# Routing of a soft mixture of experts: logits from raw rows, token softmax in halves, its denominators applied behind the up products

**Profiler page.** How to read it: one execution, slowest core, us unless ns; L and a number is a source line. 1 busy time by engine, 2 the same in 40 slices (tenths; PEclk the granted TensorE clock), 3 DMA queues, 4 the chain that set the end, 5 groups by cost and what they waited for, 6 DMA issues and landing times. The chain is left out here.

```text
span 356.5 us, 6301 instructions; the slowest of 8 cores (350.9 to 356.5 us)
## 1 busy us (share of the span) xinstructions
PE 300.0 (84%) x2544; PEld 185.5 (52%) x2544; DVE 199.6 (56%) x319; ACT 126.5 (35%) x292; POOL 86.7 (24%) x70
## 2 busy tenths in 40 slices
PE   0899999947787988999789999999999948769983
PEld 1774478623433546888566345444444424646562
DVE  4999966999999999999855211111211201010113
ACT  1111154789999779687234000010000000000013
POOL 1000123025789986766511000000000000000000
PEclk9999999965999999999998999999999989998998
DMA  7999601999997261533690599999999999999970
GB/s 189 331 329 219 146 2 24 356 317 345 332 352 266 71 247 50 158 109 99 208 353 23 175 307 321 340 340 345 338 342 335 347 349 340 311 309 343 347 262 26
DMA packets 13221, 89.13 MB, mean 250 GB/s; under 512 B 1724, under 2 KB 2492, under 8 KB 4808
## 3 DMA queue, kind: packets, MB, share of 16 engines
q1 hardware_dynamic: 13036, 88.62, 76.1%
q10 hardware_dynamic: 156, 0.11, 0.1%
HBM read 88.49 MB, written 0.24 MB: 249 GB/s over the span
## 5 line engine op out<-in xcount | busy, mean ns | idle before, releaser
L1235 DVE TENSOR_TENSOR_SCAN late_slots<-late_slots,psum 128x864 f32<-128x864 f32 x32 | 62.3, 1951 | 1.4 <-PE psum L740 0.3
L1684 ACT ACTIVATE mix_flat<-psum 128x192 f32<-128x192 f32 x16 | 5.3, 331 | 139.2 <-PE psum L1624 139.2
L1728 DVE TENSOR_TENSOR mix_flat<-psum,owner 128x288 f32<-128x288 f32 x16 | 7.3, 457 | 77.1 <-PE psum L1632 77.1
L979 ACT ACTIVATE late_slots<-late_slots,behind_slots 128x280 f32<-128x280 f32 x96 | 43.6, 521 | 13.0 <-DVE late_slots L1235 9.4
L1098 POOL TENSOR_TENSOR late_slots<-late_slots 128x864 f32<-128x864 f32 x17 | 34.3, 2018 | 14.3 <-DVE late_slots L1235 12.9
L749 PE MATMUL psum<-late_slots,ident 128*128 128x432 f32 x68 | 30.4, 571 | 4.3 <-POOL late_slots L1098 4.2
L1328 PE MATMUL psum<-early_slots,xs_flat 128*16 128x384 f32 x252 | 32.7, 506 | 0.0
L1624 PE MATMUL psum<-early_slots,rows 128*32 128x192 f32 x504 | 27.5, 344 | 5.7 <-DMA early_slots<-in_experts 5.7
L1710 DVE COPY rows<-psum 128x384 f32<-128x384 f32 x16 | 8.9, 558 | 41.3 <-PE psum L1328 36.9
L1102 POOL TENSOR_TENSOR late_slots<-late_slots 128x864 f32<-128x864 f32 x14 | 28.2, 2022 | 12.2 <-DVE late_slots L1235 12.2
L1214 DVE TENSOR_TENSOR psum<-late_slots,psum 128x864 f32<-128x864 f32 x28 | 29.7, 1061 | 2.2 <-PE psum L694 0.7
(11 more groups left out here) (240 smaller groups left out, 451.0 us busy)
## 6 DMA issues: line engine op xcount, KB each, us to landing
early_slots<-in_experts SPq DMA_DIRECT2D x42, 1152.0 KB, 29.3
late_slots<-in_experts SPq DMA_DIRECT2D x11, 1152.0 KB, 24.8
middle_slot<-in_experts SPq DMA_DIRECT2D x6, 1152.0 KB, 28.8
early_slots<-in_x_rest SPq DMA_DIRECT2D x3, 1512.0 KB, 18.8
w_slot<-in_experts SPq DMA_DIRECT2D x2, 1152.0 KB, 36.4
late_slots<-c_kept SPq DMA_DIRECT2D x5, 432.0 KB, 4.2
late_slots<-in_experts SPq DMA_DIRECT2D x2, 768.0 KB, 37.3
early_slots<-in_x_rest SPq DMA_DIRECT2D x2, 756.0 KB, 18.7
```

Source lines behind the costliest of these rows:

```text
L979: last = nc.scalar.activation(images(chunk(mem.decay[u % DECAYS], k))[:, :, live], images(chunk(mem.dt[d], c))[:, :, live], ACT.Exp, scale ...
L1235: nc.vector.tensor_tensor_scan(tile[:, order], mem.decay[u % DECAYS][:, order], in_psum(u)[:, order], 0.0, ALU.mult, ALU.add).then_inc(sca ...
```

**Old kernel.**

- time: 360.26 us, median of 3
- profiled execution's own time: 358.35 us
- its span on the slowest core: 356.5 us
- PE busy: 300.0 us, 84%
- DVE busy: 199.6 us, 56%
- ACT busy: 126.5 us, 35%
- DMA: 89.13 MB, mean 250 GB/s
- chain that ended last: PE 28%, DMA into the early slots 11%, queue 3%, ACT 1%

**Reference program.**

```python
xn = _l2norm(x, axis=2)                      # x: h behind the layernorm
phin = scale * _l2norm(phi, axis=0)
logits = einsum('bmd,dnp->bmnp', xn, phin)
d = softmax(logits, axis=1)                  # over the tokens of an image
c = softmax(logits over the experts, axis=-1)
xs = einsum('bmd,bmnp->bnpd', xn, d)
h = gelu(einsum('bnpd,ndh->bnph', xs, w1) + b1)
ys = einsum('bnph,nhd->bnpd', h, w2) + b2
y = einsum('bnpd,bmnp->bmd', ys, c)
# and then: h = layernorm(h + y)
```

**Change tried.** The rows of x + mixer are copied to SBUF by ACT as they are done, the statistics read the copy, and the raw rows are turned (`turn_raw`). The columns of `phin` are centred, so that raw rows give the logits up to the factor `norm`. The logits with tokens on partitions are made first, scaled by `norm`, and turned for the other softmax, which runs in two halves and isn't divided; its reciprocal denominators are spread to the rows of the up products by a small product (`factor`), and the copy of the up products multiplies by them. POOL makes the normalised rows `xn`. The normalisation of h is left to `expert_stage`, in place in PSUM, as are the transposes of c. Idle transposes: none at the stage's start, 6, 2 and 3 around the turned exponentials, and two between each dispatch product's block and the next. Removed lines stand in the kernel above; longer runs of them are left out here.

```diff
...
-HOLD_LAID = 3
+HOLD_LAID, HOLD_SOFTMAX, HOLD_BETWEEN = 3, (6, 2, 3), 2
...
                 for half in range(2):
-                    nc.vector.scalar_tensor_tensor(mem.phin[:, half], mem.phi.rearrange("p (a n) -> p a n", a=2)[:, half],
-                                                   mem.phi_scale, mem.phi_n2, ALU.mult, ALU.mult)
+                    centred = nc.vector.scalar_tensor_tensor(mem.phin[:, half], bank(mem, 5, EXPERTS, DH), -1.0 / D,
+                                                             mem.phi.rearrange("p (a n) -> p a n", a=2)[:, half], ALU.mult, ALU.add)
+                chain.settle(ve, centred)
+                for half in range(2):
+                    nc.vector.scalar_tensor_tensor(mem.phin[:, half], mem.phin[:, half], mem.phi_scale, mem.phi_n2, ALU.mult, ALU.mult)
...
+                for half in range(2):
+                    last = nc.tensor.matmul(bank(mem, 5, EXPERTS, DH), mem.ones[0:DH, 0:DH],
+                                            mem.phi[:, half * EXPERTS:(half + 1) * EXPERTS], start=half == 0, stop=half == 1)
                 last.then_inc(phi_sums, 1)
...
+                for a in range(2):
+                    pe.wait_ge(turn_kept, 2 + a)
+                    turn_raw(nc, mem, a).then_inc(turn_made, 1)
...
+                for a in range(2):
+                    act.wait_ge(out_made, a + 1)
+                    nc.scalar.activation(mem.raw[:, 2 * a:2 * a + 2, :], bank(mem, a, 2 * D, BLK).rearrange("p (i d) -> p i d", i=2),
+                                         ACT.Copy).then_inc(turn_kept, 1)
+                act.wait_ge(turn_made, 3)
+                nc.scalar.activation(mem.rawT[0], raw_turned(mem, 0), ACT.Copy)
...
-                row_stats(nc, mem, ve, out_psum, out_made, 1)
+                row_stats(nc, mem, ve, lambda i: mem.raw[:, i, :], turn_kept, 2)
 SUM_BANK = 0
+TURN_RAW_BANK = 2
+def turn_raw(nc, mem, a):
+    for half in range(2):
+        for i in (2 * a, 2 * a + 1):
+            last = nc.tensor.transpose(bank(mem, TURN_RAW_BANK + a, BLK, DH, (2 * half + i - 2 * a) * BLK), mem.raw[:, i, half * DH:(half + 1) * DH],
+                                       mem.ident[0:BLK, 0:BLK])
+    return last
+def raw_turned(mem, a):
+    return bank(mem, TURN_RAW_BANK + a, T, DH).rearrange("p (h t) -> p h t", h=2)
...
+                "chain var std norm_made rawT_kept lc_made lc_scaled xn_made lT_made tok_shift tok_exp tok_summed slot_shift "
+                "slot_exp d_turned d_masked late_masked mask_made xs_zeroed weighed factor_made xs_made").split()))
+        lT_psum = [bank(mem, k, 2 * BLK, EXPERTS) for k in (4, 6)]
+        lc_psum = [bank(mem, k, 2 * EXPERTS, BLK).rearrange("p (i n) -> p i n", i=2) for k in (5, 7)]
+        d_psum = [bank(mem, k, 2 * EXPERTS, BLK) for k in (5, 7)]
         d_split = [x.rearrange("p (a n e) -> p a e n", a=2, e=2) for x in d_psum]
-        c_psum = bank(mem, C_TURNED_BANK, T, EXPERTS)
+        factor_psum = bank(mem, 7, FOURS)
...
+                step.settle(pool, nc.gpsimd.memset(mem.factor, 0.0))
+                pool.wait_ge(norm_made, 1)
+                for i in range(NBLK):
+                    nc.gpsimd.tensor_scalar(mem.xn[:, i, :], mem.raw[:, i, :], mem.moments[:, i, 0:1], mem.norm[:, i:i + 1],
+                                            ALU.subtract, ALU.mult).then_inc(xn_made, 1)
+                    pool.wait_ge(xn_made, i + 1)
+                pool.wait_ge(lT_made, 2)
+                for part in (slice(0, 2 * T), slice(3 * T + NBLK * EXPERTS, XS_COLS)):
+                    nc.gpsimd.memset(mem.xs_flat[:, part], 0.0).then_inc(xs_zeroed, 1)
+                pool.wait_ge(xs_zeroed, 2)
+                pool.wait_ge(tok_summed, 1)
+                pool.wait_ge(slot_shift, 1)
+                pool.wait_ge(d_turned, 2)
+                nc.gpsimd.memset(mem.xs_flat[:, 2 * T:3 * T + NBLK * EXPERTS], 0.0).then_inc(xs_zeroed, 1)
             @block.vector
             def _(ve):
                 chain = Tally(chain_sem)
                 layernorm_scale(nc, mem, ve, chain, var_ready)
                 ve.wait_ge(std_ready, 1)
                 chain.settle(ve, nc.vector.scalar_tensor_tensor(mem.norm, mem.rstd, 1e-12, mem.norm, ALU.mult, ALU.max))
...
+                nc.vector.reciprocal(mem.norm, mem.norm).then_inc(norm_made, 1)
+                ve.wait_ge(norm_made, 1)
+                for a in range(2):
+                    blocks = slice(2 * a, 2 * a + 2)
+                    ve.wait_ge(lc_made, a + 1)
+                    nc.vector.tensor_tensor(mem.lc[:, blocks], lc_psum[a],
+                                            mem.norm[:, blocks].unsqueeze(2).broadcast_to([BLK, 2, EXPERTS]), ALU.mult).then_inc(lc_scaled, 1)
+                def over_tokens(a):
+                    return mem.tok_stat[:, 4 * a:4 * a + 4].unsqueeze(2).broadcast_to([EXPERTS, 4, M])
+                for a in range(2):
+                    lT = lT_psum[a].rearrange("p (b t) -> p b t", t=M)
+                    eT = mem.eT[:, 2 * a * BLK:2 * (a + 1) * BLK].rearrange("p (b t) -> p b t", t=M)
+                    ve.wait_ge(lT_made, a + 1)
+                    chain.settle(ve, nc.vector.tensor_reduce(mem.tok_stat[:, 4 * a:4 * a + 4], lT, AX.X, ALU.max))
+                    nc.vector.tensor_tensor(eT, lT, over_tokens(a), ALU.subtract).then_inc(tok_shift, 1)
                 over_slots = mem.slot_stat.unsqueeze(2).broadcast_to([BLK, NBLK, EXPERTS])
...
+                ve.wait_ge(mask_made, 3)
+                ve.wait_ge(xn_made, NBLK)
                 ve.wait_ge(d_turned, 1)
-                ve.wait_ge(mask_made, 7)
                 for a in range(2):
                     for i in range(2):
                         step = nc.vector.tensor_scalar(mem.d_pair[:, a, :, i, :], d_split[0][:, a], mem.mask[:, i:i + 1], None, ALU.mult)
                     step.then_inc(d_masked, 1)
...
+                ve.wait_ge(tok_exp, 2)
+                ve.wait_ge(tok_shift, 2)
+                peaks = chain.add(nc.vector.tensor_reduce(mem.slot_stat, mem.lc, AX.X, ALU.max))
+                sums_at = chain.add(nc.vector.tensor_reduce(mem.tok_stat, mem.eT.rearrange("p (b t) -> p b t", t=M), AX.X, ALU.add))
+                ve.wait_ge(chain.sem, peaks)
+                nc.vector.tensor_tensor(mem.c_soft, mem.lc, over_slots, ALU.subtract).then_inc(slot_shift, 1)
+                ve.wait_ge(chain.sem, sums_at)
+                nc.vector.reciprocal(mem.tok_stat, mem.tok_stat).then_inc(tok_summed, 1)
+                cells = mem.ident[0:EXPERTS, 0:EXPERTS]
+                nc.vector.tensor_reduce(mem.of_four, cells.rearrange("p (g r) -> p g r", r=4), AX.X, ALU.add)
+                chain.settle(ve, nc.vector.tensor_reduce(mem.in_four, cells.rearrange("p (g r) -> p r g", r=4), AX.X, ALU.add))
+                ve.wait_ge(tok_summed, 1)
+                ve.wait_ge(mask_made, 8)
+                nc.vector.tensor_tensor(mem.weights, mem.in_four.unsqueeze(2).broadcast_to([EXPERTS, 4, IMAGES]),
+                                        mem.tok_stat.unsqueeze(1).broadcast_to([EXPERTS, 4, IMAGES]), ALU.mult).then_inc(weighed, 1)
                 ve.wait_ge(xs_made, 1)
-                ve.wait_ge(xs_zeroed, 1)
+                ve.wait_ge(xs_zeroed, 3)
                 lay_wide(nc, mem, slice(0, 2)).then_inc(begun.wide_laid, 1)
                 lay_wide(nc, mem, slice(2, PAIRS)).then_inc(begun.wide_laid, 1)
...
+                ve.wait_ge(slot_exp, 1)
+                chain.settle(ve, nc.vector.tensor_reduce(mem.slot_stat, mem.c_soft, AX.X, ALU.add))
+                chain.settle(ve, nc.vector.reciprocal(mem.slot_stat, mem.slot_stat))
+                nc.vector.tensor_tensor(mem.c_soft, mem.c_soft, over_slots, ALU.mult)
+                chain.settle(ve, nc.vector.reciprocal(mem.rstd, mem.rstd))
+                nc.vector.scalar_tensor_tensor(mem.shift, mem.moments[:, :, 0], -1.0, mem.rstd, ALU.mult, ALU.mult)
             @block.scalar
             def _(act):
+                nc.scalar.activation(mem.rawT[1], raw_turned(mem, 1), ACT.Copy).then_inc(rawT_kept, 1)
                 act.wait_ge(var_ready, 1)
                 nc.scalar.activation(mem.norm, mem.moments[:, :, 1], ACT.Sqrt, scale=float(D))
                 nc.scalar.activation(mem.rstd, mem.rstd, ACT.Sqrt).then_inc(std_ready, 1)
...
+                act.preload_act_table(ACT.Exp)
+                for a in range(2):
+                    half = mem.eT[:, 2 * a * BLK:2 * (a + 1) * BLK]
+                    act.wait_ge(tok_shift, a + 1)
+                    nc.scalar.activation(half, half, ACT.Exp).then_inc(tok_exp, 1)
+                act.wait_ge(d_turned, 2)
+                act.wait_ge(mask_made, 3)
+                act.wait_ge(xn_made, NBLK)
                 for i in range(2):
                     step = nc.scalar.activation(mem.d_pair[:, 2:4, :, i, :], d_split[1], ACT.Copy, scale=mem.mask[:, i:i + 1])
                 step.then_inc(late_masked, 1)
                 act.wait_ge(slot_shift, 1)
```

(99 more changed lines are left out.)

52 lines of the change are left out of this document (8 added, 44 removed).

**Predicted.** Behind routing the weight stream was taken to bound the kernel. Up products beginning 3.0 us earlier plus 0.9 us from the kept clock made 3.9 us together, giving 356.4 us, range 354.2 to 359.2.

**Effect.** Run time went up by 0.68%.

| | before | after |
|---|---|---|
| time, median | 360.72 us (7 runs, 359.4 to 361.33) | 362.83 us (7 runs, 362.39 to 363.32) |
| profiled execution's own time | 358.35 us | 362.83 us |
| its span on the slowest core | 356.5 us | 361.1 us |
| PE busy | 300.0 us | 301.2 us |
| POOL busy | 86.7 us | 91.0 us |

The ratio to the kernel before is 1.0068, 95% interval 1.0045 to 1.0091. The forecast was 356.4 us, and the range ended at 359.2. The spans differ by more than the times (4.6 us) because the profiled execution of before was one of its faster ones.

The account below looks back on a forecast made before the run.

Parts of the forecast that it names:

- four normalised rows: Routing, beside the softmax: POOL needs about 2.2 us for its four rows, so masks start at 186.4 us.
- the clock term: Dispatch and first up group: idle transposes between dispatch products keep the clock in most executions; 0.9 of 1.3 us counted.
- the sixteen idle transposes at the stage's start: Start of routing: these are gone, yet the clock should mostly hold; 0.9 of the 1.3 us was counted.
- the end moves with the first refill of the weight slots: Behind routing: the kernel's end moves with the time at which the first up products are done and free weight slots.
- The stage started half a microsecond later: Start of routing: the stage begins at 182.8 us, half a microsecond later for the copies ahead of it.
- The shortened chain: Routing, from stage start at 182.8 us to first up products at 191.4 us, 3.0 us earlier than before.
- dispatch, laying and factors: End of routing: dispatch from 186.8 to 190.4 us, then laying, factors and idle transposes 1.0 us.
- The side that was named as the way to lose: Routing: POOL's rows delay dispatch, clock falls within softmax, longer expert-stage start adds; about 362 us; slower by over 0.5%: 0.07.
- the additions: Expert stage start: transposes of c and four normalisations of about 0.45 us on ACT, covered by the weight stream.

**Why the prediction was wrong.**

**What failed.** The forecast was 3.9 us faster; the kernel became 0.68% slower (0.45 to 0.91). The prediction gave POOL (GpSimd) about 2.2 us for its four normalised rows, from the moment when the norms were known, so that they would be there when the softmax was: 3.5 us from the stage's start. They were there at 6.3 us on every core. The rows took 4.31 to 4.33 us, which is 2.1 of the 2.8 us missed; the rest is that POOL began them only 1.97 us from the stage's start, 0.6 behind the norms (1.35), as it was still making the masks and their tables. In the kernel as it was written the masked exponentials wait for all four rows, since they overwrite POOL's input, and so on the slowest core PE (TensorE) stood idle for 2.51 us between the turned exponentials and the dispatch products:

```profile
L1407 POOL TENSOR_SCALAR mix_flat<-rows,moments,norm x4: 1005/1006/1011, 186.1 to 189.4; 72x192 f32<-72x192 f32 x4
```

The duration was put at half its size. The profile of before had no POOL instruction of that kind and size to take it from, but it had two tensor-tensor operations:

```profile
L1098 POOL TENSOR_TENSOR late_slots<-late_slots 128x864 f32<-128x864 f32 x17 | 34.3, 2018 | 14.3 <-DVE late_slots L1235 12.9
175.60 1.07 POOL L1146 TENSOR_TENSOR late_slots<-late_slots 128x288 f32<-128x288 f32 x1 [1.31 <-DVE late_slots L1235]
```

A straight line through 2.02 us for 864 columns and 1.07 for 288 gives 0.91 us for 192, so 3.6 us for four rows. That is an estimate from another operation, yet it would have shown the wait.

The Trainium skill, "GPSIMD Engine Reference", section "4.1 Engine selection", advises VectorE for elementwise work, puts GpSimd at about half its speed with two inputs and near line rate with one. This operation streams one tensor, and on the same operands it took 1.05 us on POOL against 0.37 us on DVE (VectorE), 2.9 times as much. The advice agrees with the traces, the figure for one input doesn't, and the measurement decides.

**The main cause.** The kernel became slower because PE waited for POOL's rows, and above all because PE's clock was halved through the dispatch and the first up products. In the profiled execution of the changed kernel all eight cores ran all or nearly all of the dispatch products, and most of the first up products, at a granted clock of 0.50; before, four cores kept 1.00 through the stage and four fell to 0.50 only at the end of the dispatch or just behind it. The dispatch took up to 5.56 us instead of 2.8 to 2.95, and the weight load behind the first up products was queued 17.0 us from the stage's start instead of 14.9 (means of eight cores). That such a wait does this is shown by a wait of the same length put into the kernel before (POOL zeroes a buffer once more and the dispatch waits for it): PE idle for 2.55 us ahead of the dispatch, all cores at 0.50 within or behind the wait, and 1.47% more time (1.03 to 1.91%, or 5.3 us), of which only 2.5 us is the later dispatch. The other way round, with two of POOL's four rows given to DVE the changed kernel fell from 1.0068 to 1.0007 of the time before; with POOL's rows kept but idle transposes (transposes whose result nobody reads) filling PE's gaps, all eight cores stayed at 1.00, the load was queued at 13.0 us instead of 17.0, and the time fell to 1.0019; with rows split and transposes added ahead of the wait it came to 0.9974, faster than before, where the forecast was 0.989. So the wait and the clock account for the loss, but taking most of them away does not bring the forecast gain. The wait is not all of it either: the clock fell ahead of it on three cores (see the clock term below).

The wait could have been shorter without moving any work. The masked exponentials that DVE writes lie over the first two of POOL's four input rows alone, and these were done at 4.1 us, where the turned exponentials were there at 4.0 (4.5 to 5.0 on the three cores whose clock had fallen by then) and the masks began at 6.4. No run shows what that gives.

**The clock term.** The prediction counted 0.9 us gained because idle transposes between the dispatch products would keep the clock. They came too late: the clock was lost on every core ahead of the first pair of them. Without them the kernel took 1.0049 instead of 1.0068 of the time before, which is not clearly apart, and the load behind the first up products was queued about 1 us earlier. The prediction noted that the sixteen idle transposes at the stage's start were gone, and took it too lightly: on three cores the clock fell between 184 and 187 us, before the wait. With ten such transposes put back around the turning of the raw rows and the logits, every core kept 1.00 up to 189 us, in each of the three kernels that had them.

**What held.** The prediction said that the end moves with the first refill of the weight slots. For a later refill it does: 2.6 us later gave 2.5 us in the changed kernel, and 5.3 us later gave 5.3 (3.7 to 6.8) in the kernel before with the wait. For an earlier one it isn't shown: three kernels queued the load about 0.9 to 1.3 us earlier (means, with the later start of the stage) and came to 1.0007, 1.0019 and 0.9974. The stage started half a microsecond later, as forecast. The shortened chain came near its forecast: 8.6 us from the stage's start to the first up product, and on the two cores where the rows were split and the clock stayed up it was 8.93, against 11.96 before. Part of that is luck, as two misses cancel: the dispatch began there at 5.06 us where 4.0 was forecast (0.56 of it is the rest of the wait), and dispatch, laying and factors took 3.9 where 4.6 was forecast. The side that was named as the way to lose (POOL's rows hold up the dispatch, the clock falls) is what happened, and its price of about 362 us, a loss of 1.7 us, came near the 2.5 measured. What was wrong there is the chance of 0.07 given to a loss of over 0.5%.

**What stays open.** With the clock held and POOL's rows kept, the next weight load is queued 13.0 us from the stage's start on every core, 1.9 earlier than the mean of before, and less the 0.6 us of the later start some 1.3 us should be left. The time was not lower (1.0019, 0.9989 to 1.0049). With the four normalisations of h and the multiplication by the denominators left out of the expert stage it was 0.9992 (0.997 to 1.0014), which overlaps. In the profiled executions the five kernels with these additions took 157.5 to 158.6 us from the queuing of that load to the end, the three without them 156.7 to 157.2. That points at the additions, which the prediction had put at nothing as covered by the stream; as these are single executions and not all on one chip, it isn't shown.

**What to carry to other kernels.**

Work moved to another engine "off the path" must be timed from a row of that engine for that kind of operation, and checked for when that engine is free to begin and for who waits for its last piece. A shared buffer can turn four independent rows into one wait; look up which columns really overlap before waiting for all of them. A gap on TensorE ahead of small products is priced at its length plus what a halved clock does to all that follows; read the granted clock on every core, in windows of a microsecond or two, before and behind it. Idle transposes kept the clock here when they stood in the gap; behind the fall they only delayed the next load, by about 1 us.

**What the runs showed of the hardware.**

- The granted clock read 1.00 or 0.50 in whole microseconds, and values between them only where it changed within one (0.84, 0.58). The Trainium skill, "TensorE: Matmul & The Clock Gate", section "What's actually happening", says that the gate has just these two levels; the traces agree.
- Once down, the clock stayed at 0.50 for long stretches of full PE work: on core 0 of the changed kernel from 186 to 199 us, with PE busy for 8.81 of the 9.00 us from 190 on.
- Idle fp32 transposes kept the clock. With them in the gaps it read 1.00 on all eight cores from 180 to 203 us, although PE was still idle for 0.94 us ahead of the dispatch. It isn't certain: in the one profiled execution of a second kernel with the same transposes, one core of eight fell at 192.5 us.
- A wait of 2.55 us ahead of the dispatch, in the kernel before, was followed by 0.50 on all eight cores; without the wait four of eight stayed at 1.00 through the stage.
- A TENSOR_SCALAR of 72x192 in SBUF with two operands per row takes 1.01 to 1.10 us on POOL and 0.37 us on DVE, and 0.47 us on DVE when its input is in PSUM, as in the kernel before.
- The clock is not the same on the cores of one execution: of the kernel with the split rows two cores never fell, two fell at the start of the stage and four behind the softmax, with the same instructions.
